# One first-layer burst of 32 tiles a batch and one whole second layer, with the small matmuls grouped behind each

**Profiler page.** How to read it: one execution, slowest core, us unless ns; L and a number is a source line. 1 busy time by engine, 2 the same in 40 slices (tenths; PEclk the granted TensorE clock), 3 DMA queues, 4 the chain that set the end, 5 groups by cost and what they waited for, 6 DMA issues and landing times.

```text
span 646.1 us, 10945 instructions
## 1 busy us (share of the span) xinstructions
PE 598.1 (93%) x3136; PEld 276.5 (43%) x3136; DVE 440.0 (68%) x1373; ACT 337.1 (52%) x930; POOL 404.2 (63%) x397
## 2 busy tenths in 40 slices
PE   2646999999999999999999999999999999999990
PEld 1634444444434454444444444444444444434330
DVE  4776776788676776787677776777677674746540
ACT  2224363564645656564645655564545654553525
POOL 2133856576666767686666867676675856676563
PEclk9987999999999999999999999999999999999996
DMA  5000000000100101010100001010000000000000
GB/s 181 17 16 18 2 4 14 2 2 1 33 2 2 33 1 34 2 33 1 34 1 1 34 2 34 1 34 0 20 14 1 18 1 18 1 17 1 18 18 32
DMA packets 5868, 11.23 MB, mean 17 GB/s; under 512 B 1041, under 2 KB 1330, under 8 KB 5682
## 3 DMA queue, kind: packets, MB, share of 16 engines
q1 hardware_dynamic: 5426, 10.24, 4.9%
q10 hardware_dynamic: 288, 0.25, 0.1%
q0 software_dynamic: 96, 0.04, 0.0%
HBM read 6.33 MB, written 4.19 MB: 16 GB/s over the span
## 4 chain that ended last, share of the span: by engine, by line
PE 85%; issue 4%; POOL 2%; POOLq 0%; ACT 0%; ACTq 0%
PE ps L982 34%; PE py L993 34%; PE ps L943 2%; PE ps L930 2%; PE py L1000 2%; PE ps L912 2%; PE ps L887 2%; PE ps L866 2%; PE ps L877 1%; POOL hg L393 1%; PE ps L921 1%; PE ps L1011 1%; POOL yg L379 1%; PE ps L896 1%; POOL res L385 0%
## 5 line engine op out<-in xcount | busy, mean ns | idle before, releaser
L744 DVE SCALAR_TENSOR_TENSOR hg<-ps,nb,gt 128x512 f32<-128x512 f32 x320 | 234.2, 749 | 150.5 <-PE ps L982 130.1
L393 POOL TENSOR_TENSOR hg<-rl,gt 128x512 f32<-128x512 f32 x192 | 239.3, 1276 | 115.3 <-ACT rl L527 115.2
L982 PE MATMUL ps<-xs,w1f 64*128 64x512 f32 x1024 | 237.9, 602 | 0.0
L993 PE MATMUL py<-hg,w2s 128*64 128x512 f32 x1024 | 236.3, 598 | 0.0
L527 ACT ACTIVATE rl<-ps,b1s 128x512 f32<-128x512 f32 x192 | 127.6, 684 | 57.5 <-PE ps L982 56.3
L982 PEld LDWEIGHTS ps<-xs,w1f 64*128 64x128 f32 x1024 | 94.8, 186 | 140.6 <-issue 139.9
L993 PEld LDWEIGHTS py<-hg,w2s 128*64 128x64 f32 x1024 | 67.9, 136 | 122.8 <-issue 113.0
L328 POOL TENSOR_TENSOR hcen<-h,nmean 128x512 f32<-128x512 f32 x16 | 23.1, 1443 | 49.8 <-DVE nmean L601 49.8
L485 ACT ACTIVATE spread<-gates 128x1024 f32<-128x1024 f32 x16 | 16.9, 1057 | 71.0 <-POOL gates L361 71.0
L472 ACT ACTIVATE xn<-h,shift,rstd 128x64 f32<-128x64 f32 x128 | 44.1, 427 | 11.2 <-POOL shift L367 11.2
L517 ACT ACTIVATE yn<-yc,rstd 128x64 f32<-128x64 f32 x128 | 32.3, 334 | 9.7 <-DVE rstd L788 9.7
(11 more groups left out here) (95 smaller groups left out, 605.1 us busy)
## 6 DMA issues: line engine op xcount, KB each, us to landing
xin<-in_patches SPq DMA_DIRECT2D x16, 256.0 KB, 2.7
out<-res SPq DMA_DIRECT2D x16, 256.0 KB, 2.0
w1f<-in_w SPq DMA_DIRECT2D x1, 1024.0 KB, 5.1
w2f<-in_w SPq DMA_DIRECT2D x1, 512.0 KB, 5.9
posb<-in_pos SPq DMA_DIRECT2D x1, 256.0 KB, 3.7
fixed_sb<-in_fixed ACTq DMA_DIRECT2D x1, 140.0 KB
vectors_sb<-in_vectors ACTq DMA_DIRECT2D x1, 104.0 KB, 4.4
wt<-in_tok_w POOLq DMA_DIRECT2D x2, 16.0 KB, 4.5
```

The costliest lines, as they stand in the source:

```text
L393: nc.gpsimd.tensor_tensor(hg[g % GRING][:, :], rl[n % RRING][:, :], gt[par][:, tile_of(q)], ALU.mult).then_inc(gated_pool, 1)
L744: nc.vector.scalar_tensor_tensor(hg[g % GRING][:, :], ps[bank_of(g)][:, :], nb1[:, c:c + 1], gt[par][:, tile_of(q)], ALU.max, ALU.mult).th ...
L982: nc.tensor.matmul(ps[bank_of(g)][:, :], w1f[rows, c * P:(c + 1) * P], xs[par][rows, :], start=True, stop=True).then_inc(s_done, 1)
L993: last = nc.tensor.matmul(py[tile * C:(tile + 1) * C, :], w2s[:, c * C:(c + 1) * C], hg[(g + tile) % GRING][:, :], start=c == 0, stop=c == ...
```

**Timings so far.**

| what | value |
|---|---|
| median of three runs | 648.32 us (648.27 to 648.65) |
| profiled execution, time | 648.4 us |
| profiled execution, span | 646.1 us |
| TensorE matmul busy (PE) | 598.1 us, 93% of the span |
| VectorE busy (DVE) | 440.0 us, 68% |
| GpSimd busy (POOL) | 404.2 us, 63% |
| ScalarE busy (ACT) | 337.1 us, 52% |
| granted TensorE clock, mean | 0.984 |
| hcen on GpSimd, stretch 300 to 370 us | 1,444 ns, 1 a batch |
| spread on ScalarE, the same stretch | 1,057 ns, 1 a batch |
| gates on GpSimd, the same stretch | 782 ns, 1 a batch |
| FIND_INDEX8 on VectorE, the same stretch | 170 ns, 8 a batch |

**Task.**

```python
def _L0_ffn_ref(x, gate_w, gate_b, w1, b1, w2, b2, gamma, beta):
    gate_logits = x @ gate_w + gate_b
    topk_vals, topk_idx = jax.lax.top_k(gate_logits, K)
    topk_w = jax.nn.softmax(topk_vals, axis=-1)
    h = jax.nn.relu(jnp.einsum('bsh,ehf->bsef', x, w1) + b1)
    expert_out = jnp.einsum('bsef,efh->bseh', h, w2) + b2
    sel = jnp.take_along_axis(expert_out, topk_idx[:, :, :, None], axis=2)
    moe = jnp.sum(topk_w[..., None] * sel, axis=2)
    y = x + moe
    ...
    return (y - mu) / jnp.sqrt(var + EPS) * gamma + beta
...
h = _L0_tok_ref(x, L0_tok_W, L0_tok_b, L0_tok_pos_embed)
h = h + _L0_attn_ref(_layernorm(h, axis=-1), ...)
h = h + _L0_ffn_ref(_layernorm(h, axis=-1), ...)
```

**Change tried.** The rounds are gone. In a step TensorE now issues all 32 hidden tiles of batch `s`, three groups of small matmuls, all 16 chunks of the second layer of the same batch, and then the other small matmuls. The ring of gated tiles has 32 places instead of 16. The steps of the other engines are put in a new order: each takes its part of the 32 tiles first and the small work of the other batches behind it. `copy_m` moves from VectorE to ScalarE. The small results get other banks. A batch is embedded one step earlier than before and stored two steps earlier (`s - 1` instead of `s - 3`). The arithmetic and the number of matmuls stay.

The diff, cut to the constants, the steps and the waits ahead of a hidden tile:

```diff
-ROUNDS = 4
-BURST = STEP // ROUNDS
-BANKS = BURST - 1
-GRING = 2 * BURST
+BANKS = 7
+GRING = STEP
...
         def pipeline(eng, step):
-            for s in range(-3, B + 3):
+            for s in range(-4, B + 1):
                 step(s, s % 2)
...  gpsimd
+                if has(s):
+                    for q in range(STEP):
+                        if on_pool(q):
+                            gate_chunk(s, par, q)
+                if has(s + 2):
+                    add_attention(s + 2, par)
+                if has(s + 3):
+                    center_tokens(s + 3, 1 - par)
+                if has(s + 1):
+                    exp_gap(s + 1)
+                    gate_sum(s + 1)
+                if has(s + 2):
+                    shift_again(s + 2)
+                if has(s + 1):
+                    weigh_experts(s + 1)
+                if has(s - 1):
+                    times_gamma(s - 1)
+                    add_residual(s - 1)
+                if has(s + 2):
+                    add_beta(s + 2)
...  scalar
+                if has(s):
+                    for q in range(STEP):
+                        if on_pool(q):
+                            relu(s, q)
+                if has(s + 3):
+                    square_heads(s + 3)
+                    square_tokens(s + 3)
+                if has(s - 1):
+                    square_last(s - 1)
+                    root_last(s - 1)
+                if has(s + 2):
+                    root_again(s + 2)
+                if has(s + 3):
+                    roots(s + 3)
+                if has(s + 2):
+                    normalise_again(s + 2)
+                if has(s + 1):
+                    spread_gates(s + 1)
+                if has(s - 1):
+                    scale_last(s - 1)
+                if has(s):
+                    copy_y(s)
+                if has(s + 3):
+                    copy_m(s + 3)
+                if has(s + 1):
+                    copy_gates(s + 1, 1 - par, 0)
+                    copy_gates(s + 1, 1 - par, 1)
+                if has(s + 3):
+                    copy_t(s + 3)
+                if has(s + 2):
+                    copy_x(s + 2, par)
+                if has(s + 3):
+                    copy_ht(s + 3)
...  vector
+                if has(s + 3):
+                    add_position(s + 3, 1 - par)
+                if has(s + 2):
+                    attention_matrix(s + 2)
+                    add_identity(s + 2)
+                if has(s):
+                    for q in range(STEP):
+                        if not on_pool(q):
+                            gate_chunk(s, par, q)
+                if has(s + 1):
+                    add_gate_bias(s + 1)
+                if has(s + 2):
+                    scale_attention(s + 2, par)
+                if has(s + 3):
+                    head_sums(s + 3, 1 - par)
+                    token_sums(s + 3)
+                    token_mean(s + 3)
+                if has(s + 1):
+                    top_values(s + 1)
+                    top_gap(s + 1)
+                if has(s + 3):
+                    center_heads(s + 3, 1 - par)
+                if has(s - 1):
+                    add_ffn(s - 1)
+                if has(s + 2):
+                    statistics(s + 2, 0)
+                    statistics(s + 2, 1)
+                    aggregate(s + 2)
+                if has(s + 3):
+                    head_squares(s + 3)
+                    token_squares(s + 3)
+                if has(s + 2):
+                    scale_again(s + 2)
+                if has(s + 1):
+                    top_places(s + 1)
+                    places_as_floats(s + 1)
+                    mark_experts(s + 1)
+                    first_weight(s + 1)
+                if has(s - 1):
+                    invert_last(s - 1)
+                if has(s + 3):
+                    token_scale(s + 3, 1 - par)
+                    head_denominators(s + 3)
+                    invert_heads(s + 3)
+                    normalise_heads(s + 3)
...  tensor
+            def small_read(s, n):
+
+                if n == 1:
+                    pe.wait_ge(ht_copied, min(s + 3, B))
+                if n in (2, 3):
+                    pe.wait_ge(g_copied, 2 * s + n - 1)
+                if n == 4:
                     pe.wait_ge(xs_ready, min(s + 2, B))
+                if n == 5:
+                    pe.wait_ge(am0_ready, min(s + 3, B))
+                if n == 6:
                     pe.wait_ge(h_ready, min(s + 4, B))
...
+                if q >= BANKS:
+                    slot_read(g - BANKS)
+                else:
+                    if s > 0:
+                        slot_read(g - STEP % BANKS if q < STEP % BANKS else g - STEP % BANKS - BANKS)
+                    small_read(s, q)
...
+                if has(s):
+                    for q in range(STEP):
+                        hidden(s, par, q)
+                if has(s + 1):
+                    gate_logits(s + 1, 1 - par)
+                if has(s + 2):
+                    attention(s + 2)
+                if has(s - 1):
+                    tokens_again(s - 1)
+                if has(s):
+                    for c in range(CHUNKS):
+                        combine(s, par, c)
+                if has(s + 3):
+                    gram(s + 3)
+                if has(s + 1):
+                    turn_gates(s + 1, 0)
+                    turn_gates(s + 1, 1)
+                if has(s + 3):
+                    times_v(s + 3)
+                if has(s + 2):
+                    turn_x(s + 2)
+                if has(s + 4):
+                    embed_patches(s + 4, par)
+                if has(s + 3):
+                    turn_tokens(s + 3)
+                    times_k(s + 3)
```

More of the change, by code:

```diff
@@ L51 @@
 STEP = CHUNKS * TILES
-ROUNDS = 4
-BURST = STEP // ROUNDS
-BANKS = BURST - 1
-GRING = 2 * BURST
+BANKS = 7
+GRING = STEP
 RRING = 4
 EPS = 1e-5
+TURN = 8
 POOL_SLOTS = (1, 3, 5)
 def on_pool(g):
-    return g % BURST in POOL_SLOTS
+    return g % TURN in POOL_SLOTS
 def pool_gated(g):
-    return g // BURST * len(POOL_SLOTS) + sum(x <= g % BURST for x in POOL_SLOTS)
+    return g // TURN * len(POOL_SLOTS) + sum(x <= g % TURN for x in POOL_SLOTS)
 def dve_gated(g):
@@ L243, in bank_of @@
         def bank_of(g):
-            return g % BURST % BANKS
+            return g % STEP % BANKS
         def tile_of(q):
@@ L300, in step @@
             def step(s, par):
-                if has(s + 3):
-                    load(s + 3, 1 - par)
-                if s == -3:
+                if has(s + 4):
+                    load(s + 4, par)
+                if s == -4:
                     load_later_constants()
-                if has(s - 3):
-                    store(s - 3)
+                if has(s - 1):
+                    store(s - 1)
             pipeline(sp, step)
@@ L452, in copy_ht, with copy_m @@
                 nc.scalar.activation(ht[:, :], ps[1][:, :], ACT.Copy).then_inc(ht_copied, 1)
+            def copy_m(k):
+                act.wait_ge(m_done, k + 1)
+                nc.scalar.activation(maug[:, :], ps[5][0:C + 1, 0:C + 1], ACT.Copy).then_inc(m_copied, 1)
             def copy_t(k):
                 act.wait_ge(t_done, k + 1)
-                nc.scalar.activation(tm[:, :], ps[3][0:C + 1, 0:C], ACT.Copy).then_inc(t_copied, 1)
+                nc.scalar.activation(tm[:, :], ps[5][0:C + 1, 0:C], ACT.Copy).then_inc(t_copied, 1)
             def root_again(k):
@@ L479, in copy_x @@
                 wait(act, s_done, STEP * (k - 1))
-                nc.scalar.activation(xs[par][:, :], ps[1][:, :], ACT.Copy).then_inc(xs_ready, 1)
+                nc.scalar.activation(xs[par][:, :], ps[4][:, :], ACT.Copy).then_inc(xs_ready, 1)
             def spread_gates(k):
@@ L491, in copy_gates @@
                 wait(act, y_pairs, CHUNKS * (k - 1))
-                nc.scalar.activation(gt[par][:, half * W:(half + 1) * W], ps[1 + half][:, :],
+                nc.scalar.activation(gt[par][:, half * W:(half + 1) * W], ps[2 + half][:, :],
                                      ACT.Copy).then_inc(g_copied, 1)
@@ L528, in relu @@
                                      bias=b1s[:, c:c + 1]).then_inc(relu_done, 1)
-            def relu_burst(s, r):
-                for n in POOL_SLOTS:
-                    relu(s, r * BURST + n)
             def step(s, par):
[L535 to L563, removed]
@@ L584, in add_position @@
                 wait(dve, h2_ready, k - 1)
-                nc.vector.tensor_tensor(h[par][:, :], ps[2][:, :], posb[:, :], ALU.add).then_inc(h_ready, 1)
+                nc.vector.tensor_tensor(h[par][:, :], ps[6][:, :], posb[:, :], ALU.add).then_inc(h_ready, 1)
             def head_sums(k, par):
@@ L646, in normalise_heads @@
                     .to_broadcast([P, T, HEADS, HD]), ALU.mult).then_inc(n_ready, 1)
-            def copy_m(k):
-                dve.wait_ge(m_done, k + 1)
-                nc.vector.tensor_copy(maug[:, :], ps[3][0:C + 1, 0:C + 1]).then_inc(m_copied, 1)
```

(149 more changed lines are left out.)

**Outcome.** Faster: a run takes 3.1% less time than it did.

The changed kernel takes 628.11 us (median of four runs, 627.88 to 628.46) where the kernel before takes 648.3 us. The ratio is 0.9691 with a 95% interval of 0.9679 to 0.9703: 20 us faster. The profiled span falls from 646.1 to 626.4 us.

The account below looks back on a forecast made before the run. The prediction took TensorE to bound the steady part, at 36.53 us a step. It summed 648 + 36 (longer steps) - 13 (shorter end) = 671 us, with a range of 655 to 688 us.

Parts of the forecast that it names:

- the floor: TensorE's steady part: a step of 36.53 us without gaps can't become shorter, since no matmul is taken away.
- way to the other side: Small work returns in time, a step pays under 0.5 us, shorter end: about 640 us; chance of faster 0.12.
- the new wait: TensorE after the second layer waits for small work from other engines; step about 39.3 us, 2.8 us more.
- +36 us of the sum: Steady steps: 2.8 us more each, in some 13 full steps.
- the turned gates: TensorE, after the second layer: done with them, the second layer and the Gram matrix near 35.4 us.
- ScalarE's copy of the Gram matrix: After the second layer: ends at 36 us; TensorE waits for it with 2.4 us of small matmuls left.
- wait of the second hidden tile: Start of the next first-layer burst: the tile waits for the copy of the turned tokens; no separate size given.
- The second norm's root: ScalarE's small work during the second layer: the root waits behind the squares, to about 27 us.
- ScalarE's squares: Small work behind the burst: the squares take (3.8 + 3.0) / 2 = 3.4 us a batch.
- the shorter end: Kernel end: with the store two steps earlier only one batch is left for GpSimd; about 13 us go.
- The filling: Start of the kernel, before the steady steps: should take about as long as before.
- The burst of 32 tiles with seven banks: First layer: the burst holds; eight tiles take TensorE 3.63 us, VectorE's five 3.75 us, and the banks cover the lag.

**Why the prediction was wrong.**

The main cause of the outcome: TensorE bounds the kernel and uses its array in three ways, as two row halves (first layer), as two column halves (second layer) and whole (small matmuls). It changes between them 4 times a step instead of 12, and a change costs it 0.14 to 0.18 us. The steady step went from 36.53 to 35.77 us with the same matmuls, and to 35.12 us where the one wait that the change brought (the second hidden tile's, for turned tokens) was taken away as well. That this price is paid for the change itself was shown by putting the same seven small matmuls a batch into the changed kernel in one row (651.8 us) or one by one among the second layer (683.4 us) or the first (689.7 us): 14 more changes a batch, in 16 batches, cost 32 to 38 us more than the row. The Trainium skill, page "TensorEngine Tiling (Array Packing)", section "Key Properties", states that a change of tiling mode drains TensorE. The traces fit this: they show the price and the first weight load behind a change starting no earlier than its matmul. How the price is shared between emptying the array and loading the weights no run here shows.

The point that failed first was the floor. The prediction said that a step of 36.53 us without gaps can't become shorter when no matmul is taken away, and that the change can only bring waits. The chain of waits showed TensorE without a gap because the loss at a border (a change between two ways of using the array) is counted inside the matmuls on either side of it. A matmul's start-to-start distance, compared at a border and inside a group, would have shown it: a group of 16 second-layer instructions took 3.59 us where eight pairs at their running rate take 3.43 us. The prediction's own way to the other side, about 640 us, kept this floor too.

The second point that failed was the size and even the presence of the new wait, and in time it is the larger one: +36 us of the sum, where the steady steps became 0.76 us shorter. The prediction added the small work up in program order behind the burst, and found a step 2.8 us longer: TensorE done with the turned gates near 35.4 us, waiting for ScalarE's copy of the Gram matrix at 36 us, with 2.4 us of small matmuls and a wait of the second hidden tile behind it. Of these waits only the last came. No row gave the 35.4 us, and everything else was done with time to spare. In the timeline of the kernel after (a step whose burst began 306.93 - 35.77 = 271.16 us):

```profile
292.84 0.24 ACT L505 ACTIVATE sq<-yc 128x64 f32<-128x64 f32 x1
292.99 0.18 ACT L505 ACTIVATION_READ_ACCUMULATOR sq<-yc 128x1 f32 x1
...
294.66 0.18 ACT L505 ACTIVATION_READ_ACCUMULATOR sq<-yc 128x1 f32 x1
...
295.24 0.30 ACT L464 ACTIVATE std<-stats,epsc 128x8 f32<-128x8 f32 x1
...
297.56 0.19 DVE L731 RECIPROCAL wt<-gden 128x8 f32<-128x8 f32 x1
...
298.84 0.79 POOL L360 TENSOR_TENSOR gates<-gat 128x128 f32<-128x128 f32 x1
299.66 1.06 ACT L487 ACTIVATE spread<-gates 128x1024 f32<-128x1024 f32 x1 [0.80 <-POOL gates L360]
...
303.90 1.04 PE L930 MATMUL ps<-fixed_sb,spread 128*128 128x128 f32 x8
...
304.10 0.22 ACT L454 ACTIVATE maug<-ps 65x65 f32<-65x65 f32 x1 [0.48 <-PE ps L883]
...
304.78 0.28 PE L891 MATMUL ps<-kvaug,maug 65*65 65x64 f32 x2
```

Counted from the start of the burst, TensorE was done with the turned gates at 33.6 us (forecast 35.4), and the copy of the Gram matrix ended at 33.2 us (36), 0.46 us before TensorE used it. The gates were spread at 300.72 us, 3.2 us before TensorE turned them. The second norm's root came at 24.4 us (forecast 27), the weight at 26.6 (30), the gates at 28.5 (32). The term that was sized most wrongly among those that the prediction shows was ScalarE's squares: 3.4 us, the sum of the busy time of the squares and of the reads of their sums. A read begins before its square has ended (292.99 against 292.84 + 0.24), so that eight pairs took 294.84 - 292.84 = 2.0 us. By the gates the excess had grown to 3.5 us, more than the 3.2 us that were really in reserve there, and so a reserve was forecast as a wait.

The third point, the shorter end, had the right direction and the wrong size: 13 us forecast, 3.9 us measured behind the last second-layer matmul. Two batches, not one, were left for GpSimd behind the last burst, against three before. The prediction took the chain's last TensorE piece, at 615.44 us, for the last second-layer matmul. The chain had only left TensorE there for GpSimd; the last group of second-layer matmuls ran from 623.24 to 630.33 us:

```profile
623.24 7.09 PE L993 MATMUL py<-hg,w2s 128*64 128x512 f32 x32
```

The filling was forecast as unchanged and came 1.4 us longer.

Two points held. The burst of 32 tiles with seven banks is not slowed by the evictions: with the centred tokens turned (transposed) earlier on TensorE it ran in 13.93 us instead of 14.58, at the same eviction work. And the second hidden tile does wait for the copy of the turned tokens: with that wait alone taken away the kernel took 619.9 us, 8.2 us less than the changed kernel.

Not all of the gain is changes of kind. From the first hidden tile to the last second-layer matmul the kernel after takes 17.2 us less. Added up from start to start, the second layer gives 7.1 us of it (242.4 to 235.4 us), the small matmuls 6.8 us (96.4 to 89.5 us) and the first layer 3.2 us (235.2 to 232.0 us). The second layer holds no wait in either kernel, so its part lies at the borders. Of the small matmuls' part some 1.7 us are an estimate for 16 instructions that now run before the first hidden tile (at their lengths in a steady step), and 0.3 us a wait for ScalarE that fell away. Of the first layer's part 2.5 us lie in the first two groups of the kernel before, which took 4.80 and 4.97 us where the others take 3.63; they hold waits of 1.10 and 0.45 us for ScalarE's relu. That leaves about 12.7 us for the borders, with 187 changes of kind in the kernel before and 64 after, and the wait for the turned tokens already taken off. This split was read from the two traces and not tested by itself.

**What to carry to other kernels.**

A TensorE without gaps in the profile need not be at its floor: compare the start-to-start distance at a border between kinds of matmul with that inside a group, and count the borders. In this kernel it paid to keep matmuls that use the array in row halves, in column halves or whole in few long groups; the buffers and the small work of the neighbouring batches have to allow it. To size a chain of many small operations, take the length of a run of them from the timeline, not the sum of their busy times.

**What the runs showed of the hardware.**

- A change between row halves, column halves and the whole array costs TensorE 0.14 to 0.16 us where a single small matmul stands between two changes, and 0.18 us as the mean of the 8 changes that a step was spared (36.53 to 35.12 us). About 0.1 us of it lies at the end of the group before the change.
- The first weight load behind such a change starts together with its matmul (351.94 us both, in the kernel with the extra matmuls among the second layer); inside the second layer it starts 0.43 us ahead (325.27 against 325.70 us, kernel after).
- The first layer's two row halves can run staggered without loss: with the second tile 0.65 us late, the rest of the burst kept its rate, and only the 0.65 us at its start were lost (14.58 against 13.93 us without the wait).
- Two GpSimd operations changed length with their place in the step: the centred tokens from 1,443 to 1,093 ns (mean of 16) and the power from 1,648 to 1,982 ns. What ran beside them differs between the two kernels; the cause was not tested.
